# Recommendation tower with 26 embedding tables: six of the eight projection products placed ahead of the products of rows, and the late stages left in one piece

### What is the reference?

```python
e = stack([tbl_f[ids[:, f]] for f in range(26)], axis=1)      # (2048, 26, 64)
x = layer_norm(dense_t @ Wd.T, gd, bd)                        # (2048, 128)
y = layer_norm(einsum('bnd,ed->bne', e, Ws), gs, bs)          # (2048, 26, 128)
y = einsum('bne,pn->bep', y, Wsi)
y = layer_norm(y, gsi, bsi)                                   # over 32 projections
T = concatenate([x[:, None, :], swapaxes(y, 1, 2)], axis=1)   # (2048, 33, 128)
Z = einsum('bnd,bmd->bnm', T, T)
z = layer_norm(Z[:, TRIL_I, TRIL_J] @ Wl.T, gl, bl) * mask    # 528 -> 512, 384 in use
h = concatenate([z, dense_t], axis=1)
h = maximum(h @ W_top1 + b_top1, 0)                           # 512
h = maximum(h @ W_top2 + b_top2, 0)                           # 256
out = h @ W_top3
```

### What does the change do?

`project` is split. `project_upper` holds its first six products (those that read the bias rows and `fold_hi`) and runs right behind `take_high`, where the first part of the late stages stood; it waits for `norm_done` (the normalised y of the previous quarter) but not for `fold_out`. `project_lower` holds the last two products (`fold_lo`), waits for `fold_out` and stays where `project` stood. The first part of the late stages moves behind `gram`, directly ahead of the second part. The number of products, their operands and the order on the other engines stay.

```diff
-            def project(q):
-                pe.wait_ge(fold_out, q + 1)
+            def project_upper(q):
                 await_(pe, norm_done, q)
-                terms = [(bs_rows, wsum_rows[:].rearrange("p s q -> p (s q)")), (wg_hi, fold_hi[:]),
-                         (wg_lo, fold_hi[:]), (wg_hi, fold_lo[:])]
+                terms = [(bs_rows, wsum_rows[:].rearrange("p s q -> p (s q)")), (wg_hi, fold_hi[:]), (wg_lo, fold_hi[:])]
                 for n, (w, f) in enumerate(terms):
                     for h in range(2):
                         rows = slice(h * D, (h + 1) * D)
-                        mm = pe.matmul(y_banks[:, h * 512:(h + 1) * 512], w[rows, :], f[rows, :],
-                                       start=(n == 0), stop=(n == len(terms) - 1))
+                        pe.matmul(y_banks[:, h * 512:(h + 1) * 512], w[rows, :], f[rows, :], start=(n == 0), stop=False)
+
+            def project_lower(q):
+                pe.wait_ge(fold_out, q + 1)
+                for h in range(2):
+                    rows = slice(h * D, (h + 1) * D)
+                    mm = pe.matmul(y_banks[:, h * 512:(h + 1) * 512], wg_hi[rows, :], fold_lo[rows, :], start=False,
+                                   stop=True)
                 mm.then_inc(y_done, 1)
...
                     take_high(q - 1)
 
-                if not last:
-                    first_part(q)
+                    project_upper(q - 1)
                 if q < QUARTERS:
                     g_product(q)
                 if 1 <= q <= QUARTERS:
-                    project(q - 1)
+                    project_lower(q - 1)
...
                 if not last:
+                    first_part(q)
                     second_part(q)
```

### Where does the old version spend its time?

How to read it: one execution, slowest core, us unless ns; L and a number is a source line. 1 busy time by engine, 2 the same in 40 slices (tenths; PEclk the granted TensorE clock), 3 DMA queues, 4 the chain that set the end, 5 groups by cost and what they waited for, 6 DMA issues and landing times.

```text
span 580.3 us, 19064 instructions
## 1 busy us (share of the span) xinstructions
PE 487.2 (84%) x8007; PEld 365.5 (63%) x8007; DVE 391.5 (67%) x674; ACT 323.4 (56%) x824; POOL 400.0 (69%) x420
## 2 busy tenths in 40 slices
PE   0478778998989999898988889988888888988766
PEld 0345456676767676767666676757666676856545
DVE  2787788767777767677676776667775776767510
ACT  1323655656665656656565656556565666555531
POOL 5777877777777777777777777777777777774000
PEclk9979889999999999999999999999999999999997
DMA  8111223232322222222223222322223222222100
GB/s 322 25 28 32 51 45 61 51 60 48 58 50 55 52 59 52 50 56 52 53 53 59 49 58 45 62 49 51 52 50 60 49 57 47 50 51 43 22 16 1
DMA packets 64984, 31.67 MB, mean 55 GB/s; under 512 B 45058, under 2 KB 57603, under 8 KB 64644
## 3 DMA queue, kind: packets, MB, share of 16 engines
q0 software_dynamic: 13312, 13.66, 13.6%
q1 hardware_dynamic: 51156, 13.80, 11.2%
q10 hardware_dynamic: 432, 3.01, 1.3%
HBM read 25.16 MB, written 5.25 MB: 52 GB/s over the span
## 4 chain that ended last, share of the span: by engine, by line
POOL 52%; issue 18%; PE 14%; DVE 7%; ACT 5%; DMA 2%; SPq 0%; ACTq 0%
POOL emb L280 52%; PE tower_bank L386 2%; PE tower_bank L406 2%; PE prod_bank L332 2%; DMA ids_sb<-in_ids 2%; DVE var L768 1%; PE y_banks L362 1%; PE gram_bank L432 1%; PE fold_bank L343 1%; ACT square L572 1%; PE tower_bank L416 1%; ACT fold_hi L611 1%; DVE prod L744 1%; DVE var L747 1%; PE gram_bank L373 1%
## 5 line engine op out<-in xcount | busy, mean ns | idle before, releaser
L280 POOL DMA_INDIRECT emb<-in_table,ids_sb x390 | 375.1, 962 | 118.9 <-issue 118.3
L507 ACT ACTIVATE std<-var,eps 128x32 f32<-128x32 f32 (+2 forms) x128 | 39.8, 311 | 153.3 <-DVE var L747 100.7
L744 DVE TENSOR_TENSOR prod<-prod_bank,emb 128x512 f32<-128x512 f32 (+1 forms) x64 | 37.8, 591 | 105.5 <-PE prod_bank L332 78.5
L343 PE MATMUL fold_bank<-fold_w,emb_n 128*128 128x192 f32 (+4 forms) x512 | 85.6, 311 | 14.5 <-DVE emb_n L763 14.0
L343 PEld LDWEIGHTS fold_bank<-fold_w,emb_n 128*128 128x128 f32 x512 | 78.6, 194 | 18.3 <-DVE emb_n L763 12.8
L768 DVE TENSOR_REDUCE var<-square 128x32 f32<-128x1024 f32 x64 | 78.1, 1220 | 10.6 <-ACT square L572 4.9
L739 DVE TENSOR_TENSOR tt<-y_banks,rstd 128x1024 f32<-128x1024 f32 x64 | 77.9, 1217 | 0.6
L332 PE MATMUL prod_bank<-gram_w,emb_t 128*128 128x128 f32 x416 | 62.9, 291 | 10.5 <-ACT emb_t L534 9.1
L332 PEld LDWEIGHTS prod_bank<-gram_w,emb_t 128*128 128x128 f32 x416 | 52.9, 196 | 21.7 <-ACT emb_t L534 21.6
L572 ACT ACTIVATE square<-y_banks 128x1024 f32<-128x1024 f32 x64 | 64.3, 1005 | 1.8 <-PE y_banks L362 1.8
L373 PEld LDWEIGHTS gram_bank<-tt 128*32 128x32 f32 x4096 | 44.6, 111 | 29.7 <-issue 27.8
(11 more groups left out here) (141 smaller groups left out, 952.1 us busy)
## 6 DMA issues: line engine op xcount, KB each, us to landing
emb<-in_table,ids_sb POOLq DMA_INDIRECT x390
bounce<-gram_s SPq DMA_DIRECT2D x64, 80.0 KB
pairs<-bounce SPq DMA_DIRECT2D x256, 20.0 KB
dense_in<-in_dense_t SPq DMA_DIRECT2D x16, 128.0 KB
wl_sb<-in_wl ACTq DMA_DIRECT2D x1, 1280.0 KB, 6.9
w_sb<-in_w ACTq DMA_DIRECT2D x1, 1280.0 KB, 10.9
w_sb<-in_w SPq DMA_DIRECT2D x1, 512.0 KB, 11.5
emb<-in_table,first_sb POOLq DMA_INDIRECT x26
```

The costliest lines, as they stand in the source:

```text
L280: pool.indirect_dma_start(emb[i % 2][:, k, h, :], None, table[:, :], bass.IndirectOffsetOnAxis(ap=at, axis=0)).then_inc(gathered[i % 2][m] ...
L343: mm = pe.matmul(fold_bank[:, c * PR:(c + width) * PR], merged(emb_n[:, k:k + 1, :, :]), fold_w[:, k, s0:s0 + width, :].rearrange("p s q - ...
L744: dve.tensor_tensor(merged(prod[:, c, :, :]), prod_bank[:, 0:len(CG[m]) * P], merged(emb[i % 2][:, c, :, :]), ALU.mult).then_inc(prod_done, 1)
```

### How fast was the old version?

| | us |
|---|---|
| time, median of three | 580.26 |
| the profiled execution, its own time | 582.14 |
| its span | 580.3 |
| TensorE busy (matmuls) | 487.2 (84%) |
| GpSimd busy | 400.0 (69%) |
| VectorE busy | 391.5 (67%) |
| ScalarE busy | 323.4 (56%) |
| one gather and the gap behind it | 0.94 + 0.30 |
| the last gather's start | 530.1 |
| fifteen products of `hidden1`, at 526.15 in the chain of waits | 1.01 |
| granted TensorE clock, 100 to 540 us | 1.00 of full |

### Faster or slower?

New time over old: 1.0755, so slower.

The changed kernel takes 625.4 us (median of five executions, 621.5 to 626.3) against 580.3 us: 1.0755 of the time before, 95% interval 1.0734 to 1.0776, 45 us slower. The profiled execution is the fastest of the five, 621.51 us with a span of 619.7 us, so its trace holds 39.4 of the 45 us (619.7 less the 580.3 of the span before).

A forecast was written before the change was run, and what follows sets the result against it. Gathers bound the kernel only late; the new TensorE-VectorE chain, 32.8 us a tile, passes their 32.5. Twelve tiles 18 us less 8.6 slack, 9.4, plus early tiles about 1 and tail 1: 11 us, so 591.5 us, range 583 to 597.

The forecast's parts named there:

- a serial loop over TensorE and VectorE: Products of rows wait behind the upper six for VectorE's normalisation, and VectorE waits for them: 32.8 us a tile.
- the slack of 8.6 us: Up to the turn at 525.13: twelve tiles at 31.3 us would end at 516.5, so 8.6 us are slack.
- the tail: End of the run, after the twelve tiles: one step's loss, 1 us.
- The term of the early tiles: Tiles ahead of the twelve counted from 140.87: the new order adds about 1 us.
- The term of a tile: Each tile loses 1.5 us: third quarter about 1.15, first 0.2, second 0.2, fourth nothing; twelve tiles make 18 us.
- the 0.95 forecast: Third quarter: products of rows start at about 269.5 instead of 268.56, 0.95 us later.
- the gain it was to inherit from the fourth: First quarter: the quarter before it gains a little, so its loss was taken as 0.2 us.
- The other side: Under 0.7 us a tile, late products filling the waits, stays hidden by the gathers; shorter tail, 578 us; no separate chance.

### Why was the prediction wrong: the loop was there, but three of its terms were too small?

**The main cause.** The upper six products overwrite the banks from which VectorE normalises the previous y, so they wait for it; VectorE, once done, waits for the products of rows, which now stand behind the six. With the six left in that place but written to other banks, so that they needn't wait (their part of y is then left out), the kernel took 581.6 us (0.9987 to 1.0015 of the kernel before) instead of 625.4. So the wait, with what follows from it, is the loss, and not the 0.75 us that the six occupy ahead of the products of rows: in a full tile these cost nothing (31.3 us, as before). By the turn of step 14 that kernel was still 2.3 us late, 1.9 of them from step 3, where it waits as the changed kernel does; the gathers hid them. The other half of the change is nearly free by itself: the late stages moved behind the pair products, with the projection whole, gave 583.7 us, 0.4% more, with a tile 0.7 us longer that the gathers mostly hide. Putting the late stages' first part back ahead of the six, in the changed kernel, brought only 8 us (617.4 us), since it then delays the products of rows itself.

The steps of one tile at full clock and with no wait for gathers, in us from the start of one step's turning products to the next, by quarter, beginning with the third ("the turn of step 14" below is the start of those of step 14):

| kernel | third | fourth | first | second | tile | time |
|---|---|---|---|---|---|---|
| before | 8.82 | 7.93 | 8.64 | 5.90 | 31.3 | 580.3 |
| changed | 10.29 | 7.99 | 9.17 | 6.26 | 33.7 | 625.4 |
| changed, the six not waiting | 8.45 | 7.99 | 8.60 | 6.25 | 31.3 | 581.6 |
| changed, low part of z behind the normalisation | 9.38 | 7.99 | 9.17 | 6.26 | 32.8 | 605.4 |
| changed, late products ahead of the six | 9.60 | 8.88 | 8.81 | 6.43 | 33.7 | 617.4 |

**What held.** That nothing is removed and only an order moves; that a serial loop over TensorE and VectorE arises; that the third quarter pays most and the fourth nothing; and that the kernel before has slack against the gathers, whose 32.5 us a tile the late tiles of that kernel show (turns at 347.68 and 380.20). This last was tested: with the new order in the first eight steps alone the turn of step 8 was 9.4 us late and the kernel took 582.1 us, 1.0013 of the time before (0.9996 to 1.0031), because 8.8 us (384.3 us from the turn of step 14 to that of step 62, less twelve tiles of 31.3) had been waits for gathers. So the slack of 8.6 us was right, and can be spent only once. By the turn of step 62, 0.4 us of the loss was left.

**What failed.** The prediction said 591.5 us, 583 to 597: a loss of 18 us in the twelve tiles, 1 in the early tiles and 1 in the tail, less the slack. The twelve tiles were short by 11 us, the early tiles by nearly as much and the tail by 3; the slow clock was left out of the sum.

- The term of the early tiles: 1 us was put down, 11.75 us were lost by the turn of step 14, 7.9 of these by the turn of step 8 (102.09 instead of 94.22). The early steps have no late products, and the prediction, which priced the change in steps that have them, took them as nearly free. An early step shows the bare loop. In the kernel before, the products of rows of step 7 start 1.4 us after its turn (89.65 and 88.28); in the changed kernel 2.9 us after it (TensorE timeline):

```profile
94.61 0.49 PE L318 MATMUL turn_bank<-a_sb,emb 128*128 128x128 f32 x3
95.59 0.39 PE L351 MATMUL fold_bank<-fold_hi,minus 128*128 128x512 f16 x1 [0.49 <-ACT fold_hi L615]
96.76 0.39 PE L360 MATMUL y_banks<-wsum_rows,bs_rows 64*128 64x512 f16 x2 [0.78 <-DVE tt L743]
...
97.51 0.94 PE L332 MATMUL prod_bank<-gram_w,emb_t 128*128 128x128 f32 x6
```

With the six not waiting, the turn of step 8 came at 95.98, so 6.1 of the 7.9 us go with the wait; the other 1.8 arise in step 3, where that kernel too waits (1.81 us; the step takes 10.05 us for 8.17). The 6.1 us hold slow clock too: from 54 to 90 us the mean granted clock was 0.91 before, 0.81 in the changed kernel and 0.86 with the six not waiting. How many of the 6.1 us that makes was not measured.

- The term of a tile: 1.5 us was put down, 2.4 measured. The third quarter lost 1.47 and not 1.15 us: the products of rows came 1.04 us later (3.54 against 2.50 us after the turn), close to the 0.95 forecast, but the work behind them grew by another 0.4, not 0.2. The first lost 0.53 and not 0.2, because the gain it was to inherit from the fourth didn't come; the second lost 0.36 and not 0.2. Over twelve tiles that is 29 us instead of 18. Comparing the changed kernel with the one whose six don't wait, the third quarter's 1.84 and the first's 0.57 us are the wait, and the other two are equal; what the second quarter loses by the order alone (6.25 for 5.90) the third gains (8.45 for 8.82).

- A term that was missing: the clock. Three times between the turns of step 14 and step 62, and once more in the tail, a third quarter takes 11.6 us and not 10.3. The granted clock falls there. First the TensorE timeline, then two stretches of 4 us, the slow one and one at full clock, in which the third figure from the end is the mean granted clock:

```profile
254.41 0.39 PE L351 MATMUL fold_bank<-fold_hi,minus 128*128 128x512 f16 x1 [0.19 <-ACT fold_hi L615]
256.51 0.61 PE L360 MATMUL y_banks<-wsum_rows,bs_rows 64*128 64x512 f16 x2 [1.71 <-DVE tt L743]
256.91 0.63 PE L360 MATMUL y_banks<-fold_hi,wg_hi 64*128 64x512 f16 x2
257.34 0.63 PE L360 MATMUL y_banks<-fold_hi,wg_lo 64*128 64x512 f16 x2
```

```profile
256.00:260.00 4.00, 3.49 (x15) 1.84 (x15) 0.65 (x2) 0.00 (x0) 3.05 (x4) 0.57 0.27 45
188.00:192.00 4.00, 2.89 (x86) 1.89 (x87) 2.08 (x3) 0.20 (x1) 3.08 (x4) 1.00 0.35 65
```

Behind the same idle time the second and third pair start 0.43 us apart instead of 0.22: 1.2 instead of 2.4 GHz. The three cost 1.35 us each. The Trainium skill (TensorE: Matmul & The Clock Gate, Part 1) says that the clock gate has those two levels and follows how busy the engine has been recently; the trace agrees as to the levels. In the kernels that removed, shortened or filled the third quarter's wait of 1.7 us, the granted clock stayed at 1.00 from the turn of step 14 to that of step 62, so the falls follow from the wait too.

**The sum by the trace.** Up to the turn of step 14: 11.75. From there to the turn of step 62: 12 x 2.42 = 29.0, plus 3 x 1.35 = 4.0, less the 8.8 of waits for gathers that vanish, 24.3 (measured 23.6). The tail: 4.1, of which 3.1 are its one slow-clock third quarter (11.4 us for 8.3). Together, with the measured 23.6, 39.4 us, the difference of the two spans. The other executions of the changed kernel take up to 5 us more than the profiled one; where in them that time lies, no trace shows.

**Which part of VectorE's stream is on the loop** was tested by moving one operation. The low part of z stood ahead of the normalisation and waited 0.5 us for ScalarE. Behind it, the wait of TensorE fell from 1.72 to 0.78 us and the third quarter from 10.3 to 9.4 in the tile of the table, and the kernel came to 605.4 us, 20 us less. Between the two profiled executions the difference is 16.9 us: 13.7 between the turns of step 14 and step 62, of which some 4 are the clock drops that are gone, 4.3 behind them, less 1.1 before.

**The other side** named by the prediction, that under 0.7 us a tile would stay hidden, is true as a rule of this kernel (the late stages moved alone make a tile 0.7 us longer, and the time grows by 0.4% only), but a tile here lost 2.4.

One reading made ahead of the experiments fell as well. Late products put back ahead of the six, into their wait, were expected to bring the tile from 33.7 to 32.5 us; it stayed at 33.7, because the fourth quarter, whose products of rows then started 0.9 us later, lost what the third gained. A filled wait is no gain where what fills it delays the same chain.

### What carries over to other kernels?

Before a group of products is moved forward on an in-order engine, ask what it waits for: a wait for another engine's last read of a bank puts everything behind it on that engine's chain, and here a move of 0.75 us of work, which without its wait left the time unchanged, cost 45 us of 580. Price such a loop in every kind of step, the bare ones of the ramp first, because nothing there fills the waits. Slack against a slower stage (here the gathers) is a fixed sum for the whole run: an early loss and a loss per tile draw on the same 8.8 us.

### What did the hardware show?

- In the changed kernel the granted clock fell to half behind a wait of TensorE of 1.7 us, though the same wait in most tiles left it at 1.00. The low stretches show from the products at 256.51, 358.90 and 461.28 on, 102.4 us apart, about three tiles; with that wait at 0.8 us or filled with products none came between 120 and 560 us. With it at 0.8 us one came earlier, behind a wait of 1.32 us in a first quarter (granted 0.50 from 106.2 to 109.6).
- Products with 64 rows from the two halves of the partitions run side by side: two of 512 columns start together every 0.22 us, into one pair of banks or into two unrelated ones. The Trainium skill (TensorEngine Tiling (Array Packing), Key Properties) says that tiles of one mode operate independently and that a change of mode drains the engine. The trace fits the latter with some 0.1 us at each change of shape: in a fourth quarter of the changed kernel the step from `take_high` to the first of the six takes 0.33 us (266.21 to 266.54) and that from the last pair to the products of rows 0.31 (266.98 to 267.29), where a pair behind a pair takes 0.22. A change of the data type alone, in the kernel before from the last late product of 128 columns to the products of rows, adds nothing (143.32 to 143.37, as between the late products). The new order has two such changes more in each step; with the six not waiting they cost the full tile nothing.
